# A mixture-of-experts block: second expert layer in fp32, first bias in the activation, expert numbers loaded up front, padding on two queues

**Profile.** The page is one execution under the profiler, slowest core; times in us unless marked ns, Lnnn a source line. Parts: engine busy times, 40 slices in busy tenths (PEclk is TensorE's granted clock), DMA queues, the critical chain, the costliest instruction groups (busy, mean ns, idle before and its releaser), DMA issues.

```text
span 140.3 us, 2933 instructions
## 1 busy us (share of the span) xinstructions
PE 84.6 (60%) x823; PEld 64.1 (46%) x823; DVE 73.0 (52%) x255; ACT 56.9 (41%) x114; POOL 57.8 (41%) x80
## 2 busy tenths in 40 slices
PE   6469576566300027005987888878888999993000
PEld 2257355444200011003766677666776888882000
DVE  1589649998839089003954334443344464552043
ACT  3214958975975000000645433355333646550000
POOL 7776022278787710000005333454334554648040
PEclk9968999555555555555599999999999999999655
DMA  4999700011112212105323240000100010000293
GB/s 104 355 428 420 309 0 2 2 43 38 38 59 76 76 37 60 38 2 114 80 58 87 68 98 18 23 13 19 27 19 23 19 32 29 20 23 0 81 257 112
DMA packets 10751, 11.61 MB, mean 83 GB/s; under 512 B 1492, under 2 KB 9704, under 8 KB 10481
## 3 DMA queue, kind: packets, MB, share of 16 engines
q1 hardware_dynamic: 9344, 8.96, 20.1%
q0 software_dynamic: 1248, 2.12, 4.7%
q10 hardware_dynamic: 144, 0.35, 1.1%
HBM read 8.18 MB, written 3.70 MB: 85 GB/s over the span
## 4 chain that ended last, share of the span: by engine, by line
PE 39%; issue 30%; SPq 11%; DMA 8%; POOL 5%; DVE 4%
PE bank L684 7%; PE bank L685 7%; PE bank L671 4%; PE bank L673 4%; SPq L291 4%; PE bank L667 4%; PE bank L672 4%; PE bank L688 3%; SPq L292 3%; PE bank L659 3%; DMA res<-results 3%; DMA wp<-in_wpack 3%; SPq L294 2%; PE bank L681 2%; POOL x_bias L366 2%
## 5 line engine op out<-in xcount | busy, mean ns | idle before, releaser
L388 POOL DMA_INDIRECT results<-y_sb,in_rows x23 | 26.8, 1163 | 53.5 <-DVE y_sb L933 52.9
L508 ACT ACTIVATE hid<-bank 128x512 f32<-128x512 f32 x23 | 13.7, 598 | 51.0 <-PE bank L673 39.7
L933 DVE TENSOR_SCALAR y_sb<-bank,in_rows 128x128 f32<-128x128 f32 x23 | 8.1, 351 | 28.2 <-PE bank L688 28.2
L685 PE MATMUL bank<-w_lo,hid_hi 128*128 x92 | 19.6, 216 | 0.1
L684 PE MATMUL bank<-w_hi,hid_hi 128*128 x92 | 19.4, 216 | 0.1
L673 PE MATMUL bank<-xs_t,w_lo 128*128 128x128 f16 x92 | 18.5, 227 | 0.0
L671 PE MATMUL bank<-xs_t,w_hi 128*128 128x128 f16 x92 | 18.3, 229 | 0.0
L672 PE MATMUL bank<-xs_t,w_hi 128*128 128x128 f16 x92 | 18.3, 227 | 0.0
L320 POOL DMA_INDIRECT dispatched<-rows,slot x16 | 15.8, 990 | 5.1 <-issue 4.5
L928 DVE TENSOR_TENSOR hid_lo<-hid,hid_hi 128x512 f16<-128x512 f32 x23 | 15.7, 682 | 0.2 <-ACT hid_hi L513 0.2
L513 ACT ACTIVATE hid_hi<-hid 128x512 f16<-128x512 f32 x23 | 14.5, 631 | 1.9
(11 more groups left out here) (150 smaller groups left out, 158.8 us busy)
## 6 DMA issues: line engine op xcount, KB each, us to landing
w_sb<-in_w SPq DMA_DIRECT2D x2, 2048.0 KB, 11.3
in_rows<-dispatched SPq DMA_DIRECT2D x23, 65.0 KB, 1.8
res<-results SPq DMA_DIRECT2D x4, 256.0 KB, 3.7
dispatched<-pad_rows SPq DMA_DIRECT2D x9, 65.0 KB, 5.0
ctx_sb<-in_ctx_t SPq DMA_DIRECT2D x1, 512.0 KB, 5.5
out<-out_sb SPq DMA_DIRECT2D x4, 128.0 KB, 1.8
results<-y_sb,in_rows POOLq DMA_INDIRECT x23
wp<-in_wpack ACTq DMA_DIRECT2D x1, 342.0 KB, 3.7
```

The source lines that it names most:

```text
L388: pool.indirect_dma_start(results_dram, bass.IndirectOffsetOnAxis(ap=in_rows[:].bitcast(U32)[:, t, TARGET:TARGET + 1], axis=0), y_sb[:, t, ...
L508: act.activation(hid[:, t % FLAT, :, :], hid_ps[t % HID_PS][:, :].rearrange("p (b s) -> p b s", b=BLOCKS), ACT.Gelu_apprx_tanh, scale=1.0 ...
L685: pe.matmul(to, hid_hi[:, s, b, :], w2_lo[:, bass.ds(e, 1), b * P:(b + 1) * P], start=False, stop=False)
```

**Timings so far.**

- time, median of 3 runs: 143.3 us (142.46 to 143.58)
- profiled execution: 142.31 us, its span 140.3 us
- busy: TensorE matmul, VectorE, GpSimd, ScalarE: 84.6, 73.0, 57.8, 56.9 us
- mean granted TensorE clock: 0.797 of full speed
- granted clock from 30 to 60 us, from 72 to 125.5 us: 0.50, 1.00
- chain that ended last: PE 39%, issue 30%, SyncE's queue 11%, DMA 8%, GpSimd 5%, VectorE 4%

**Computes.**

```python
# x, ctx: [16, 64, 128] -> 1024 tokens of 128 features
x = x + tanh(g_xattn) * xattn(ctx, ctx, layernorm(x))      # one head, 64 tokens of each batch
x = x + tanh(g_ffn) * ffn(layernorm(x))

def ffn(x):                                  # 8 experts, top 2, hidden width 512
    probs = softmax(einsum('bsd,ed->bse', x, gate_w))
    topk_probs, topk_idx = top_k(probs, 2)
    oh = one_hot(topk_idx, 8)
    h = einsum('bsd,fed,bske->bskf', x, w1, oh) + take(b1, topk_idx)
    h = gelu(h)                              # tanh form
    y = einsum('bskf,def,bske->bskd', h, w2, oh) + take(b2, topk_idx)
    return sum(y * topk_probs[..., None], axis=-2)
```

**Patch.** The second weights are no longer split into fp16 parts: the gelu output stays in fp32 and is multiplied by the weights as they were loaded, four fp32 matmuls for a tile in place of twelve fp16 ones. The first bias leaves TensorE: gelu is applied block by block, four activations of 128 columns, with the bias taken at the expert number in a register of ScalarE. TensorE and ScalarE load all 23 expert numbers before the tiles, in groups of four; SyncE loads its rows in groups of four too. The stores of padding are shared between the queues of SyncE and ScalarE, four each.

```diff
-LANES = 32
-HID_PS, HIDS, XS, FLAT = 3, 3, 3, 2
+LOADS = 4
+LANES = 32
+HID_PS, HIDS, XS = 3, 3, 3
...
+        def table_values(engine, table, largest, t):
+            return nc.values_load_multi_w_load_instructions(
+                table[0:1, t:min(t + LOADS, N_TILES)], engines=[engine.engine], min_val=0, max_val=largest,
...
+        def pad_experts(queue, a, b):
+            at = nc.values_load_multi_w_load_instructions(
+                pad_from[0:1, a:b], engines=[queue.engine], min_val=0, max_val=PAD_ROW - SLOT_TILE,
...
+            for e in range(b - a):
+                queue.dma_start(rows_dram[bass.ds(at[e], SLOT_TILE), :], pad_rows[:]).then_inc(filled, 16)
...  (SyncE)
-            for e in range(EXPERTS):
-                at = sp.value_load(pad_from[0:1, e:e + 1], min_val=0, max_val=PAD_ROW - SLOT_TILE)
-                sp.dma_start(rows_dram[bass.ds(at, SLOT_TILE), :], pad_rows[:]).then_inc(filled, 16)
+            pad_experts(sp, 0, EXPERTS // 2)
             sp.wait_ge(table_ok, 1)
-            first = [sp.value_load(tile_rows[0:1, t:t + 1], min_val=0, max_val=PAD_ROW) for t in range(AHEAD)]
+            first = [at for t in range(0, AHEAD, LOADS) for at in table_values(sp, tile_rows, PAD_ROW, t)]
...
-                at = first[t] if t < AHEAD else sp.value_load(tile_rows[0:1, t:t + 1], min_val=0, max_val=PAD_ROW)
-                sp.dma_start(in_rows[:, t, :], rows_dram[bass.ds(at, SLOT_TILE), :]).then_inc(loaded[t], 16)
+                if t >= AHEAD and t % LOADS == 0:
+                    first = list(first) + list(table_values(sp, tile_rows, PAD_ROW, t))
+                sp.dma_start(in_rows[:, t, :], rows_dram[bass.ds(first[t], SLOT_TILE), :]).then_inc(loaded[t], 16)
...  (ScalarE)
-                elif step == W2_HIGH:
-                    weights_hi(w2_hi, w2_sb, ld_w2, w2hi_ok, g)
-
+            act.wait_ge(pads_ok, 1)
+            act.wait_ge(pads_set, 1)
+            pad_experts(act, EXPERTS // 2, EXPERTS)
...
+            act.wait_ge(table_ok, 1)
+            experts = [e for t in range(0, N_TILES, LOADS) for e in table_values(act, tile_experts, EXPERTS - 1, t)]
+            b1 = wp[:, B1:B1 + EXPERTS * BLOCKS].rearrange("p (e b) -> p e b", b=BLOCKS)
             for t in range(N_TILES):
-                act.wait_ge(hid_in_ps, t + 1)
-                if t >= FLAT:
-                    act.wait_ge(hid_lo_ok, t - FLAT + 1)
-                act.activation(hid[:, t % FLAT, :, :], hid_ps[t % HID_PS][:, :].rearrange("p (b s) -> p b s", b=BLOCKS),
-                               ACT.Gelu_apprx_tanh, scale=1.0 / WSCALE).then_inc(hid_ok, 1)
                 if t >= HIDS:
                     act.wait_ge(y_in_ps, t - HIDS + 1)
-                act.wait_ge(hid_ok, t + 1)
-                act.activation(hid_hi[:, t % HIDS, :, :], hid[:, t % FLAT, :, :], ACT.Copy).then_inc(hid_hi_ok, 1)
+                act.wait_ge(hid_in_ps, t + 1)
+                for b in range(BLOCKS):
+                    mm = act.activation(hid[:, t % HIDS, b, :], hid_ps[t % HID_PS][:, b * P:(b + 1) * P], ACT.Gelu_apprx_tanh,
+                                        bias=b1[:, bass.ds(experts[t], 1), b:b + 1], scale=1.0 / WSCALE)
+                mm.then_inc(hid_ok, 1)
...  (TensorE)
-                pe.matmul(hid_ps[t % HID_PS][:, :], bias_16[:, 0, :], sel_b[:, t, :, None].to_broadcast((P, BLOCKS, P)), start=True, stop=False)
...
-                    pe.matmul(to, hid_hi[:, s, b, :], w2_hi[:, bass.ds(e, 1), b * P:(b + 1) * P], start=False, stop=False)
-                    pe.matmul(to, hid_hi[:, s, b, :], w2_lo[:, bass.ds(e, 1), b * P:(b + 1) * P], start=False, stop=False)
-                pe.wait_ge(hid_lo_ok, t + 1)
-                for b in range(BLOCKS):
-                    mm = pe.matmul(to, hid_lo[:, s, b, :], w2_hi[:, bass.ds(e, 1), b * P:(b + 1) * P],
-                                   start=False, stop=b == BLOCKS - 1)
+                    mm = pe.matmul(to, hid[:, t % HIDS, b, :], w2_sb[:, bass.ds(e, 1), b * P:(b + 1) * P], start=False, stop=b == BLOCKS - 1)
...
-            experts = [expert_of(t) for t in range(AHEAD)]
             keep_clock(y_ps[0][:, :], CLOCK_ROWS)
+            experts = [e for t in range(0, N_TILES, LOADS) for e in table_values(pe, tile_experts, EXPERTS - 1, t)]
...
-                if t + AHEAD < N_TILES:
-                    experts.append(expert_of(t + AHEAD))
                 if t == LAG:
-                    pe.wait_ge(w2_ok, PARTS)
+                    pe.wait_ge(ld_w2, 16)
+                    pe.wait_ge(b2_ok, 1)
...  (VectorE: `low_part` of the gelu output and `weights_lo` of the second weights are dropped)
```

More of the change, by code:

```diff
@@ L62 @@
  CENTRE, CENTRED_T, COPY_CENTRED_T, HIGH, ROUTE, CHOOSE, LOW, RANKS, EXP_LOGITS, TWICE, FILL, SEND) = range(24)
-W1_HIGH, W2_HIGH = range(24, 26)
-VALUES, COPY_VALUES, NUMBERS = range(26, 29)
+W1_HIGH = 24
+VALUES, COPY_VALUES, NUMBERS = range(25, 28)
 TIMES = [-1.2, -0.2, 2.2, 3.0, 4.0, 5.8, 5.2, 5.0, 7.2, 6.9, 9.2, 9.0,
@@ L71 @@
 OFFSETS = [0, 2.7, 6.0, 8.7]
-PART_TIMES = [[7.2, 14.1, 16.1, 23.1], [21.1, 26.6, 32.1, 44.1],
-              [-12.0, 2.7], [2.3, 6.7], [6]]
+PART_TIMES = [[7.2, 14.1, 16.1, 23.1], [-12.0, 2.7], [2.3, 6.7], [6]]
 ORDER = sorted([(TIMES[step] + OFFSETS[g], step, g) for step in range(24) for g in range(GROUPS)]
@@ L107, in gated_block @@
         lane_at = sb("lane_at", [P, 1], F32)
-        lane = sb("lane", [P, 1 + BLOCKS], F32)
-        block_i = sb("block_i", [P, BLOCKS], I32)
+        lane = sb("lane", [P, 1], F32)
         tile_i = sb("tile_i", [P, N_TILES, EXPERTS], I32)
@@ L126, in gated_block @@
         w1_lo = sb("w1_lo", [P, EXPERTS, FF], F16)
[L127 to L130, removed]
+        b2_16 = sb("b2_16", [P, P], F16)
         fused = sb("fused", [P, 3 * P + 1], F32)
@@ L190, in gated_block @@
         sel = sb("sel", [P, N_TILES], F16)
-        sel_b = sb("sel_b", [P, N_TILES, BLOCKS], F16)
         in_rows = sb("in_rows", [P, N_TILES, ROW], I32)
         xs_t = sb("xs_t", [P, XS, 2, SLOT_TILE], F16)
-        hid = sb("hid", [P, FLAT, BLOCKS, SLOT_TILE], F32)
-        hid_hi = sb("hid_hi", [P, HIDS, BLOCKS, SLOT_TILE], F16)
-        hid_lo = sb("hid_lo", [P, HIDS, BLOCKS, SLOT_TILE], F16)
+        hid = sb("hid", [P, HIDS, BLOCKS, SLOT_TILE], F32)
         y_sb = sb("y_sb", [P, N_TILES, P], F32)
@@ L219, in gated_block @@
         xs_ps = [bank[0], bank[4]]
-        b1_bank = bank[7]
         hid_ps = [bank[1], bank[5], bank[3]]
@@ L248, in gated_block @@
         count_ps, table_ok = sem("count_ps"), sem("table_ok")
-        w1hi_ok, w1_ok, w2hi_ok, w2_ok, bias16_ok, bias_his = sem("w1hi_ok"), sem("w1_ok"), sem("w2hi_ok"), sem("w2_ok"), sem("bias16_ok"), sem("bias_his")
-        b1_set, b1_ps = sem("b1_set"), sem("b1_ps")
+        w1hi_ok, w1_ok, b2hi_ok, b2_ok = sem("w1hi_ok"), sem("w1_ok"), sem("b2hi_ok"), sem("b2_ok")
         loaded = [sem(f"loaded{t}") for t in range(N_TILES)]
-        xs_in_ps, xs_ok, hid_in_ps, hid_hi_ok, hid_ok, hid_lo_ok = sem("xs_in_ps"), sem("xs_ok"), sem("hid_in_ps"), sem("hid_hi_ok"), sem("hid_ok"), sem("hid_lo_ok")
+        xs_in_ps, xs_ok, hid_in_ps, hid_ok = sem("xs_in_ps"), sem("xs_ok"), sem("hid_in_ps"), sem("hid_ok")
         y_in_ps, y_ok = sem("y_in_ps"), sem("y_ok")
@@ L273, in tokens @@
             return slice(STARTS[g] * P, STARTS[g + 1] * P)
+        def table_values(engine, table, largest, t):
+            return nc.values_load_multi_w_load_instructions(
+                table[0:1, t:min(t + LOADS, N_TILES)], engines=[engine.engine], min_val=0, max_val=largest,
+                skip_runtime_bounds_check_because="VectorE clamps the table to these bounds")[1]
+        def pad_experts(queue, a, b):
+            at = nc.values_load_multi_w_load_instructions(
+                pad_from[0:1, a:b], engines=[queue.engine], min_val=0, max_val=PAD_ROW - SLOT_TILE,
+                skip_runtime_bounds_check_because="an expert's count is at most its region's tokens")[1]
+            for e in range(b - a):
+                queue.dma_start(rows_dram[bass.ds(at[e], SLOT_TILE), :], pad_rows[:]).then_inc(filled, 16)
         block = ctx.enter_context(nc.Block())
@@ L337, in _ @@
             pool.iota(lane_i[:], [[0, 1]], base=0, channel_multiplier=1).then_inc(iotas, 1)
-            pool.iota(block_i[:], [[1, BLOCKS]], base=0, channel_multiplier=0).then_inc(iotas, 1)
-            for m in (ident16, bias_16):
+            for m in (ident16, b2_16):
                 pool.memset(m[:], 0.0).then_inc(pool_set, 1)
@@ L492, in _ @@
                     weights_hi(w1_hi, w1_sb, ld_w1, w1hi_ok, g)
-                elif step == W2_HIGH:
-                    weights_hi(w2_hi, w2_sb, ld_w2, w2hi_ok, g)
+            act.wait_ge(pads_ok, 1)
+            act.wait_ge(pads_set, 1)
+            pad_experts(act, EXPERTS // 2, EXPERTS)
             act.wait_ge(ld_b, 32)
             act.wait_ge(pool_set, 6)
-            act.wait_ge(b1_ps, 1)
```

(71 more changed lines are left out.)

**Predicted.** TensorE was taken to bound the expert stage, its start hanging on SyncE's queue. From 143.3 us, 9 for the earlier start and 14.5 for the tiles' pace came off: about 120 us, range 114.5 to 127.

**Effect.** Run time went down by 20.7%.

The changed kernel takes 113.62 us (median of four runs, 113.06 to 113.99) against 143.41 us for the kernel before beside it: a ratio of 0.793, 95% interval 0.788 to 0.798. It is faster, and the time lies 0.9 us under the lower end of the forecast range. The profiled execution took 113.34 us, its span is 111.6 us, against 142.31 and 140.3 us before.

A forecast was written before the change was run, and what follows sets the result against it.

The forecast's parts named there:

- an earlier start of the expert stage: Ahead of the expert stage: first rows reach TensorE near 55 to 56 instead of 64.33, about 9 us earlier.
- the pace of its tiles: Expert stage on TensorE: a tile takes about 1.85 us instead of 2.95 early and 2.21 late, gaining 14.5 us.
- the end: Behind the tiles: the tail of scatter, read back and sum stays unchanged.
- the sum over the tiles: Expert stage: some 15 early tiles gain 1.1 us each, the last ones 0.35, given as about 16 us.
- The deduction for the slow start: First tiles of the expert stage: a slow-clock start takes 1 to 2 us off the tiles' gain of about 16.
- The split between bias and layer: TensorE, per tile: drops a bias matmul of 0.22 us; four fp32 matmuls, some 0.9, replace twelve fp16, about 1.1.
- The loads in TensorE's stream: TensorE's tiles: 2.95 us while expert numbers are still loaded, 2.21 once all are; the change drops these loads.
- the feared bottleneck: ScalarE: perhaps 1.4 us a tile expected; if over 3, about 146 us in all; chance of any slower result 0.03.
- GpSimd's scatter: Expert stage on GpSimd: about 1.5 us a tile, which should stay under TensorE's pace.

**Why the prediction was right in direction and wrong in size.**

**Direction and places.** The prediction looked for the gain in two places, 9 us from an earlier start of the expert stage and 14.5 from the pace of its tiles, and came to 120 us, with a range from 114.5. Both gains were there, 10.7 and 18.4 us, and the end was unchanged (11.4 us from the last scatter's issue to the end of the span before, 11.5 after). The time came out at 113.62 us, 0.9 us under the range. The medians lie 29.8 us apart and the spans 28.7, as the profiled execution before, 142.31 us, was a quick one of its kernel (median 143.41).

**The step that failed: the sum over the tiles.** The forecast said that some 15 early tiles gain 1.1 us each and the others 0.35, "about 16 us", less 1 to 2 for a start at slow clock: 14.5. The first sum is wrong: 15 x 1.1 + 8 x 0.35 is 19.3 us, and with the 1 to 2 taken off 17.3 to 18.3. The stage from the first rows to the last scatter shrank by 18.4 us, from 64.6 to 46.2. With the terms added up right the forecast would have been 116 to 117 us.

The deduction for the slow start was in order. The tables of busy time and granted clock by stretch show that both kernels have one, first before, from the first rows on, then after (columns: stretch, length, busy time of TensorE, its weight loads, VectorE, ScalarE and GpSimd, granted clock, DMA share, GB/s):

```profile
64.33:70.00 5.67, 5.09 (x39) 3.94 (x40) 4.71 (x8) 1.99 (x4) 0.00 (x0) 0.53 0.47 106
```

```profile
52.00:60.00 8.00, 5.66 (x49) 5.14 (x50) 4.22 (x9) 2.56 (x10) 0.00 (x0) 0.57 0.43 97
60.00:99.00 39.00, 38.35 (x482) 37.88 (x481) 11.96 (x41) 22.90 (x84) 20.81 (x22) 1.00 0.18 49
```

In both, the first five to six microseconds of tiles run near 0.5 of full speed, the lower level of 1.2 GHz, after 9.1 and 4.3 us without matmuls, and the rest at 2.4 GHz. There the tiles gain little: from the transposes of the first tile to those of the fifth it was 6.35 us before and 5.45 after. The next thirteen steps gained 14.5 us, 1.1 each as forecast, the last five 2.3, and the way from the last transposes to the last scatter 0.7.

**The pace, near for a reason that was partly luck.** A tile was forecast at 1.85 us and took 1.78. The forecast reckoned in array time: that a tile sheds the bias matmul of 0.22 us, and that four fp32 matmuls, 0.9 us, replace twelve fp16 ones, 1.1 us. The late tiles did shed 0.43 us, and the two together took 10.0 us off the stage, but not because of array time. Twelve fp16 matmuls at the pace of the first layer, 0.056 us each, are 0.67 us, less than the four fp32 ones at 0.95. They took 1.06 us in the kernel with the fp16 layer because eight of them each stood behind a register instruction, one for each matmul whose weights are addressed anew, and then they start 0.11 us apart. The last four, without one, start 0.055 us apart.

Two runs show it, both on the kernel with all of the change but the layer and the bias, which took 125.16 us. With four of these eight instructions gone and the number, types and sizes of its matmuls kept, bias matmul included, a tile fell from 2.24 to 1.78 us, the stage by 7.6 us and the kernel to 117.17 us. With the bias matmul alone taken out, 0.22 us of array time a tile, the kernel took 124.36 us, 0.8 less in all (0.9 in the stage): gaps now showed ahead of the first layer's blocks, and three matmuls with two register instructions took 0.24 us in place of 0.17, again some 0.12 for each register instruction. By the trace a tile has 16 such instructions in the kernel of 125.16 us and without its bias matmul (2.24 and 2.20 us), and 12 in the run with four fewer and in the changed kernel (1.78 in both).

So the fp32 layer gains by needing four register instructions in place of eight, with matmuls long enough to cover them. The split between bias and layer that the forecast made does not hold for the kernel with the fp16 layer; beside the fp32 layer the bias was not tried alone.

The Trainium skill, "Advanced Engine Details and Errata", section "Sequencer Loop", says that a sequencer reads instructions in order, executes control instructions itself and queues engine instructions, and that it can go on queueing others meanwhile. The trace agrees on the order in so far as matmuls of 0.056 us come 0.11 us apart when every one is preceded by a register instruction, and at 0.056 when every second one is; there the queueing did not hide the register instructions.

**The start.** 9 us were forecast. From the moment that the padding's places are known to the first rows at TensorE it went from 22.4 to 11.7 us, so 10.7. What did it was not mainly the second queue: with all padding back on SyncE, but in grouped loads, that stretch took 13.8 us. The grouped loads are worth 8.6 us of it and the second queue 2.1 (7.6 and 2.5 in three runs in which the places of the padding were known at the same moment and the last send came at the same moment). Of the second queue's share less than 1 us was left in the span: the tiles that start earlier run longer at the lower clock (granted 0.50 for 5.9 us of tiles, against 3.3 us with all padding on SyncE).

Each single load of SyncE is a load and two further register instructions, and the padding alternated load and store; a grouped one is one load for four registers, without the other two. These are the rows of the eight single table loads before:

```profile
L294 SPq TENSOR_LOAD <-tile_rows x8: 262/267/274, 57.4 to 61.7; - x8
L294 SPq FUSED_REGOPS  x8: 147/147/154, 57.7 to 62.0; - x8
L294 SPq SEQ_ASSERT  x8: 18/18/18, 57.9 to 62.2; - x8
```

From the first of them to the first read of rows it was 5.1 us (57.40 to 62.48); they follow each other in 0.55 to 0.57 us, once in 0.97. The Trainium skill, "DMA: Bandwidth & Descriptors", section "Latency and other measured facts", gives a floor of about 600 ns for such a load, unrolled by four to share it; the pace here is a little under it, and the load's own record is 0.27 us.

**The loads in TensorE's stream.** The forecast read 0.74 us a tile off the early and late pace (2.95 and 2.21 us), which is 11 us for 15 loads. That was too high: with these loads alone taken up front the kernel before took 135.25 us in place of 143.71, and the stage shrank by 8.9 us. Put back into the changed kernel, 15 of them cost the stage 5.5 us. The matmul behind a load starts 0.6 us after the one ahead of it beside the fp16 layer and 0.3 to 0.4 us after it beside the fp32 layer, against 0.06 without a load; why the fp32 layer hides more of it was not tested.

**The main cause, outright.** Of the 28.7 us of span, 10.7 are the shorter way from the padding's places to the first rows, mostly grouped loads on SyncE (8.6, or 7.6 as said); about 8.4 the expert numbers' loads taken out of TensorE's stream (64.6 to 56.2 us from the first rows to the last scatter, with the new start); and 10.0 the second layer and bias (56.2 to 46.2), of which the removal of four register instructions a tile alone gave 7.6; 0.4 were lost ahead and behind. So the measured levers are above all instructions in a queue, not data or arithmetic.

**What held otherwise.** ScalarE's four activations with a register-addressed bias, the feared bottleneck, take 1.1 us a tile (25.5 us in 23), under the 1.78 of TensorE. GpSimd's scatter at 0.98 us and a pause of 0.30 also stays under it.

**What stays open.** In the experiments the places of the padding were known 2.2 to 2.9 us later than in the changed kernel, in code that is the same. In part that is the clock: the second eight fp32 matmuls of attention took 1.05 us in the changed kernel and up to 1.91 in the experiments, where the granted clock rose to 1.00 at 12.9 to 14.5 us in place of 12.0, and the first attention scores came 0.6 to 1.4 us later. Why the clock rose later there, and what the remaining 1.5 to 1.6 us are, was not settled.

**What to carry to other kernels.**

Look in the order of an engine's queue for register instructions between short instructions that repeat, and compare the start-to-start time with that of the same instruction where it has none: here 0.11 us against 0.056 was worth 8 us of 125. Read the granted clock before paying for an earlier start: here less than 1 of 2.1 us was left at the end. Count instructions as well as array time before choosing between many short matmuls and few long ones, and load register values in groups ahead of a loop, off the queue that has to feed the next stage. And add up the terms that you wrote down: the pace was forecast to within 4%, and the sum over the tiles came out 4 us short, most of it an addition.

**What the runs showed of the hardware that was not expected.**

While GpSimd issued its indirect sends, SyncE's queue needed 7.4 us for four padding stores, and ScalarE's queue, in the same stretch, 1.9 us for the same four. With eight stores on SyncE the whole series took 9.2 us, so the four more cost only 1.9. It is not the stores alone that are slow: in the changed kernel the MOVE instruction ahead of each store takes up to 0.70 us in SyncE's queue while the sends go on, and 0.03 in ScalarE's (shortest, median, longest in ns):

```profile
L278 ACTq MOVE dispatched<-pad_rows x4: 29/29/29, 43.0 to 44.6; - x4
L278 SPq MOVE dispatched<-pad_rows x4: 29/615/702, 43.1 to 49.1; - x4
```

In the kernel before, each of the two register instructions of a single load took up to 0.70 us in that stretch; behind it they took 0.15 and 0.02. This fits the gain from grouped loads, which take such instructions out of the queue. The chain of the changed kernel shows that this queue, and not a landing, sets the first read of rows: a table load takes 0.72 us from 51.19, and the read follows at 52.09 without a wait. What slows SyncE there and not ScalarE was not tried.
